# Input normalisation on GpSimd three strips ahead, and group averages in the key bank, in a two-layer window attention kernel

### What is the reference?

```python
def _gn(v, G=32, eps=1e-5):            # group norm over an image: 32 groups of 4 channels
    g = v.reshape(B_, H_, W_, G, C_ // G)
    m = jnp.mean(g, axis=(1, 2, 4), keepdims=True)
    s = jnp.var(g, axis=(1, 2, 4), keepdims=True)
    return ((g - m) / jnp.sqrt(s + eps)).reshape(v.shape)

# layer A: windows of 7 x 7 of the image rolled by 3, 4 heads of 32, a mask on the edge windows
# layer B: windows of 7 x 7 of the image as it lies, 4 heads of 32, a relative bias table
def conv(xn, w, b, pw, pb, table):
    xw = windows(xn)                                   # (windows, 49, 128)
    q, k, v = split(xw @ w + b)
    attn = softmax(q @ k.T * scale + table)
    return unwindows((attn @ v) @ pw + pb)

x = x + conv_A(_gn(x))                                 # x: (64, 56, 56, 128) float32
x = x + conv_B(_gn(x))
```

### What was edited?

Pool normalises the strip three steps ahead, between its low part and its probabilities, into the third of three buffers. The averages go to spare columns of the key bank and stand between values and attention on PE; the key projection now waits for the copies of the averages, and ACT makes these copies ahead of the outputs. The channel statistics go to the end of DVE's step.

```diff
-        body(u, *[step_at(u + k) for k in (-2, -1, 0, 1, 2)])
+        body(u, *[step_at(u + k) for k in (-2, -1, 0, 1, 2, 3)])
...
-        stat_cols = q_bank[:, TOK:TOK + 2]
+        stat_cols = k_bank[:, TOK:TOK + 2]
...
-        xn = [sb(f"xn{i}", [128, WINS * WPAD]) for i in range(2)]
+        xn = [sb(f"xn{i}", [128, WINS * WPAD]) for i in range(3)]
...
-        def group_averages(pe, step, before):
+        def group_averages(pe, step, nxt):
...
-                    if before is not None:
-                        at_least(pe, y_taken, before.n + 1)
+                    if nxt is not None:
+                        at_least(pe, k_copied, 2 * nxt.n + 2)
...
+            def normalise(st):                       # on Pool; DVE's own is taken out
+                s, strip = st.stream, st.strip
+                at_least(pool, v_done, st.n - 2)
+                img = strip // STRIPS
+                pool.wait_ge(stats_cur[s], img * 2 + 2)
+                if s == "B":
+                    pool.wait_ge(x1_padded, img * 3 + 3)
...
+                nc.gpsimd.tensor_scalar(dst, src, cur_mean[s][:, :], cur_rstd[s][:, :],
+                                        ALU.subtract, ALU.mult).then_inc(norm_done, 1)
...
+            normalise(step_at(0))
+            def step(u, before, prev, cur, nxt, after, later):      # Pool
+                if later is not None and later.strip % STRIPS == 0:
                     publish(later.stream, later.strip // STRIPS)
                 at_phase(cur, (SPREAD, PAD), statistics)
                 if after is not None:
                     low_part(after)
+                if later is not None:
+                    normalise(later)
                 if cur is not None:
                     normalise_probs(cur, 0)
                     normalise_probs(cur, 1)
...
                     exponentials(cur, 1)                            # ACT
+                at_phase(cur, (MEAN, VAR), stat_copy(act), order="BA")
                 if prev is not None:
                     take_outputs(prev, 0)
...
                     take_outputs(prev, 1)
-                at_phase(cur, (MEAN, VAR), stat_copy(act), order="BA")
...
-                if after is not None:                               # DVE
-                    normalise(after)
                 if cur is not None:
                     row_max(cur)
...
                 if before is not None:
                     add_residual(before)
-                at_phase(cur, (CHAN,), lambda phase, s, image: channel_stats(s, image))
...
                 if nxt is not None:
                     add_table(nxt)
+                at_phase(cur, (CHAN,), lambda phase, s, image: channel_stats(s, image))
...
                 if nxt is not None:                                 # PE
+                    at_phase(prev, (MEAN, VAR), stat_copied(pe))
                     at_least(pe, hi_done, nxt.n + 1)
                     project(nxt, k_bank, 1).then_inc(k_done, 1)
                     at_least(pe, y_taken, nxt.n - 3)
-                    at_phase(prev, (MEAN, VAR), stat_copied(pe))
                     project(nxt, q_bank, 0).then_inc(q_done, 1)
...
                 if nxt is not None:
                     values(nxt, prev)
+                group_averages(pe, cur, nxt)
                 if prev is not None:
                     attend(prev)
...
-                group_averages(pe, cur, before)
                 if nxt is not None:
                     scores()
```

More of the change, by code:

```diff
@@ L67, with __init__ @@
 class Step:
-    def __init__(self, n, stream, strip, parity, leads):
-        self.n, self.stream, self.strip, self.parity, self.leads = n, stream, strip, parity, leads
+    def __init__(self, n, stream, strip, leads):
+        self.n, self.stream, self.strip, self.leads = n, stream, strip, leads
         self.g = strip if stream == "A" else strip + LAG
@@ L79, in step_at @@
     if u < ALONE:
-        return Step(u, "A", u, u % 2, True)
+        return Step(u, "A", u, True)
     if u >= STEPS - ALONE:
-        return Step(u, "B", u - TOTAL, u % 2, True)
+        return Step(u, "B", u - TOTAL, True)
     k = (u - ALONE) // 2
     if u % 2 == 0:
-        return Step(u, "A", LAG + k, 0, True)
-    return Step(u, "B", k, 1, False)
+        return Step(u, "A", LAG + k, True)
+    return Step(u, "B", k, False)
 def step_number(stream, strip):
@@ L369, in _ @@
             sp.wait_ge(buffers_set, 1)
-            def step(u, before, prev, cur, nxt, after):
+            def step(u, before, prev, cur, nxt, after, later):
                 if cur is not None and cur.stream == "A" and cur.strip + LEAD < TOTAL:
@@ L394, in _ @@
             nc.gpsimd.memset(bias_tab[:, :], 0.0)
-            for buf in (xn[0], xn[1], probs[0], probs[1]):
+            for buf in (xn[0], xn[1], xn[2], probs[0], probs[1]):
                 shape = " ".join("abcdefg"[:len(buf.shape) - 1])
@@ L437, in publish @@
                     nc.gpsimd.tensor_tensor(to[:, :], of[:, :], zero[:, :], ALU.add).then_inc(stats_cur[s], 1)
+            def normalise(st):
[5 more added lines that the diff above has]
+                    pool.wait_ge(x1_padded, img * 3 + 3)
+                off = ring_at(strip)
+                start = SHIFT * PITCH + SHIFT if s == "A" else 0
+                v = rows(xr if s == "A" else x1r, off + start, 0)
+                src = bass.AP(v.tensor, v.offset, [v.ap[0], [WS, WINS], [PITCH, WS], [1, WS]])
+                dst = xn[st.n % 3][:, :].rearrange("p (w q) -> p w q", q=WPAD)[:, :, 0:N]\
+                    .rearrange("p w (i j) -> p w i j", j=WS)
+                nc.gpsimd.tensor_scalar(dst, src, cur_mean[s][:, :], cur_rstd[s][:, :],
+                                        ALU.subtract, ALU.mult).then_inc(norm_done, 1)
             def low_part(st):
@@ L443, in low_part @@
                 nc.gpsimd.tensor_tensor(
-                    xn_lo[:, :].rearrange("p (w q) -> p w q", q=N), windows_of(xn[st.parity]),
+                    xn_lo[:, :].rearrange("p (w q) -> p w q", q=N), windows_of(xn[st.n % 3]),
                     xn_hi[:, :].bitcast(F32).rearrange("p (w q) -> p w q", q=N), ALU.subtract).then_inc(lo_done, 1)
@@ L463, in _, with step @@
             publish("A", 0)
-            def step(u, before, prev, cur, nxt, after):
-                later = step_at(u + 3)
-                if later is not None and later.n > 0 and later.strip % STRIPS == 0:
+            normalise(step_at(0))
+            def step(u, before, prev, cur, nxt, after, later):
+                if later is not None and later.strip % STRIPS == 0:
                     publish(later.stream, later.strip // STRIPS)
@@ L524, in high_part @@
                 at_least(act, norm_done, st.n + 1)
-                nc.scalar.copy(xn_hi[:, :].rearrange("p (w q) -> p w q", q=N), windows_of(xn[st.parity]))\
+                nc.scalar.copy(xn_hi[:, :].rearrange("p (w q) -> p w q", q=N), windows_of(xn[st.n % 3]))\
                     .then_inc(hi_done, 1)
@@ L613, in _ @@
             dve.wait_ge(buffers_set, 1)
[L615 to L631, removed]
             def add_table(st):
@@ L703, in invert_sums, with step @@
                     .then_inc(sums_inverted, 1)
-            def step(u, before, prev, cur, nxt, after):
-                if after is not None:
-                    normalise(after)
+            def step(u, before, prev, cur, nxt, after, later):
                 if cur is not None:
@@ L787, in values @@
             def values(st, prev):
-                w, tokens = w_qkv[st.stream], xn[st.parity]
+                w, tokens = w_qkv[st.stream], xn[st.n % 3]
                 if prev is not None:
```

### What does the profiler show before the change?

The page is one execution under the profiler, slowest core; times in us unless marked ns, Lnnn a source line. Parts: engine busy times, 40 slices in busy tenths (PEclk is TensorE's granted clock), DMA queues, the critical chain, the costliest instruction groups (busy, mean ns, idle before and its releaser), DMA issues.

```text
span 754.4 us, 36355 instructions; the slowest of 8 cores (752.6 to 754.6 us)
## 1 busy us (share of the span) xinstructions
PE 721.5 (96%) x15440; PEld 619.3 (82%) x15440; DVE 711.4 (94%) x1478; ACT 652.9 (87%) x1442; POOL 367.9 (49%) x515
## 2 busy tenths in 40 slices
PE   5699999999999999999999999999999999999996
PEld 5578787878888888888888888888888888888884
DVE  4699999999999999999999999999999999999995
ACT  1588888989999899998999899998999989998994
POOL 2245464445554555445454545545554454555441
PEclk9899999999999999999999999999999999999998
DMA  8300120111110111110111110100000000001011
GB/s 235 108 3 3 38 66 3 48 31 42 51 46 26 48 38 38 47 46 26 47 40 42 42 46 29 36 25 24 14 25 24 17 22 25 24 25 46 35 46 44
DMA packets 22312, 30.56 MB, mean 41 GB/s; under 512 B 4823, under 2 KB 21000, under 8 KB 22152
## 3 DMA queue, kind: packets, MB, share of 16 engines
q1 hardware_dynamic: 21032, 27.85, 12.2%
q10 hardware_dynamic: 1120, 0.40, 0.2%
HBM read 15.36 MB, written 12.85 MB: 37 GB/s over the span
## 4 chain that ended last, share of the span: by engine, by line
DVE 46%; PE 44%; issue 7%; DMA 2%; POOL 1%; ACT 0%; ACTq 0%; SPq 0%
DVE sums L694 9%; DVE logits L663 9%; DVE neg_max L655 8%; PE low_banks L769 8%; PE low_banks L795 7%; DVE xn L630 7%; PE q_bank L823 7%; PE low_banks L781 6%; PE o_banks L811 6%; DVE low_banks L649 3%; PE k_bank L758 3%; DVE bn_A L582 3%; DVE low_banks L643 2%; DVE x1r L674 2%; DMA ident<-in_ident 1%
## 5 line engine op out<-in xcount | busy, mean ns | idle before, releaser
L453 POOL TENSOR_TENSOR probs<-probs,inv_sums 128x392 f32<-128x392 f32 x256 | 212.5, 852 | 208.6 <-DVE inv_sums L702 208.6
L443 POOL TENSOR_TENSOR xn_lo<-xn,xn_hi 128x392 fp32r<-128x392 f32 x128 | 120.8, 944 | 154.2 <-ACT xn_hi L525 153.6
L781 PE MATMUL low_banks<-ident,probs 113*113 113x113 f32 x1024 | 138.4, 270 | 8.0 <-POOL probs L453 5.6
L781 PEld LDWEIGHTS low_banks<-ident,probs 113*113 113x113 f32 x1024 | 125.2, 178 | 22.8 <-POOL probs L453 13.0
L694 DVE TENSOR_REDUCE sums<-probs 128x8 f32<-128x392 f32 x256 | 135.5, 529 | 3.4 <-ACT probs L493 1.3
L493 ACT ACTIVATE probs<-logits 128x392 f32<-128x392 f32 x256 | 126.8, 548 | 7.8 <-DVE logits L663 7.6
L501 ACT COPY probs_t<-low_banks 128x392 f32<-128x392 f32 x256 | 126.0, 493 | 7.1 <-PE low_banks L781 6.7
L663 DVE TENSOR_TENSOR logits<-low_banks,neg_max 128x392 f32<-128x392 f32 x256 | 130.7, 550 | 1.0
L769 PE MATMUL low_banks<-k_pair,q_t 64*49 64x98 f32 x4096 | 121.1, 251 | 2.4 <-DVE logits L663 1.0
L655 DVE TENSOR_REDUCE neg_max<-low_banks 128x16 f32<-128x784 f32 x128 | 123.1, 962 | 0.1
L506 ACT ACTIVATE k_pair<-k_bank,b_k_pair_A,one_head 128x392 f32<-128x392 f32 x128 | 89.0, 695 | 32.4 <-PE k_bank L761 31.8
(11 more groups left out here) (94 smaller groups left out, 1179.0 us busy)
## 6 DMA issues: line engine op xcount, KB each, us to landing
out<-y_t SPq DMA_DIRECT2D x64, 196.0 KB, 2.3
xr<-in_x SPq DMA_DIRECT2D x56, 206.5 KB, 3.3
xr<-in_x SPq DMA_DIRECT2D x8, 295.0 KB
bias_tab<-in_bias_rev SPq DMA_DIRECT2D x49, 0.8 KB
mask_tab<-in_mask SPq DMA_DIRECT2D x1, 392.0 KB, 4.9
w_qkv_B<-in_qkv_w_B SPq DMA_DIRECT2D x1, 192.0 KB, 6.5
w_qkv_A<-in_qkv_w_A ACTq DMA_DIRECT2D x1, 192.0 KB, 5.5
group_avg<-in_group ACTq DMA_DIRECT2D x1, 64.0 KB, 4.0
```

Source lines behind the costliest of these rows:

```text
L443: nc.gpsimd.tensor_tensor(xn_lo[:, :].rearrange("p (w q) -> p w q", q=N), windows_of(xn[st.parity]), xn_hi[:, :].bitcast(F32).rearrange("p ...
L453: nc.gpsimd.tensor_tensor(heads, heads, inv, ALU.mult).then_inc(probs_done, 1)
L781: last = nc.tensor.transpose(pt_banks[0:PAIR_ROWS, half, b * 128:b * 128 + PAIR_ROWS], probs[st.n % 2][0:PAIR_ROWS, 2 * half + h, 2 * pp:2 ...
```

### How long did it take before?

| | before |
|---|---|
| time, median of 3 runs | 758.33 us (757.02 to 759.23) |
| profiled execution, its own time | 757.2 us |
| its span, slowest core | 754.4 us (cores 752.6 to 754.6) |
| granted TensorE clock | 0.986 to 0.992 |
| busy PE / DVE / ACT / POOL | 721.5 / 711.4 / 652.9 / 367.9 us |
| chain that ended last | DVE 46%, PE 44%, issue 7%, DMA 2%, POOL 1% |
| in that chain: DVE xn L630 | 7% |

### Did it help?

The kernel now needs 1.7% less time.

The changed kernel takes 745.66 us (744.83 to 746.09, 4 runs) against 758.78 us for the kernel before: a ratio of 0.983, 95% interval 0.981 to 0.985. That is 13.1 us gained where 21 had been forecast, and 0.7 us outside the range. The profiled execution has a span of 741.8 us on its slowest core, 754.6 before. The time of a kernel is the median here of the runs in which all cores kept a granted clock of about 0.99. Beside the experiments the kernel before took 758.3 us (757.6 beside the last two).

What follows compares the result with a forecast made beforehand. DVE, without a gap, was taken to bound the steps, with PE's 5.40 us as the floor once relieved. Savings of 7.5, 8 and 5.5 us made 21 us: 737.5 us predicted, range 732 to 745 us.

Steps and rivals of the forecast that it cites:

- DVE's normalisation is mostly standing, 1.12 us in stream A: On DVE, the normalisation seems to stand until Pool's products end; moving it takes 1.12 us (A) or 0.52 us (B) away.
- Pool's pass costs 0.6 to 1.1 us and fits its gap: On Pool, normalising 392 elements takes 0.6 to 1.1 us and fits the 1.7 us idle before each pair of products.
- Three strips ahead nobody waits for it: On Pool, the normalisation done three strips ahead keeps no one waiting; no time of its own was given.
- The floor of a step is 5.40 us, not 5.3: In a mixed step, PE's own list with ACT's copy of the queries remains, so 5.40 us is the least.
- 84 mixed steps save 0.09 us each, 7.5 us: Between statistics, about 84 mixed steps fall from 5.49 to 5.40 us, 0.09 us each, 7.5 us in all.
- A alone saves 8 us: While stream A runs alone, DVE bound, 14 steps fall from 5.96 us to the floor, 0.56 us each, 8 us.
- B alone: While stream B runs alone, steps are at 5.40 us already, so no saving was forecast.
- The averages save 5.5 us: On PE, averages moved between values and attention save perhaps 0.35 us in each of 16 steps, 5.5 us.
- The sum of 21 us: Whole kernel: savings of 7.5 us in mixed steps, 8 us in A alone and 5.5 us from averages, giving 737.5 us.
- the slow side: Pool's normalisation takes over 2 us, products come 0.6 us later each step, kernel about 800 us; chance of slower 0.07.

Runs made afterwards that it cites:

- the last two: The changed kernel with Pool's normalisation only subtracting the mean, 737.87 us; the changed kernel with it using plain numbers 0 and 1, 740.44 us.

### Why was the prediction right in direction and short in size?

The main cause of the gain: DVE had no gap before the change, and its normalisation stood in the way longer than it worked (1.13 us in stream A, of which 0.48 us is work). Taking it off DVE gave 7.4 of the 13.1 us. The earlier averages, with the channel statistics moved to the end of DVE's step, gave 5.3 us. The main cause of the shortfall: on Pool the same pass takes 1.71 us, and it was put on the path from the rounded input to the products of probabilities. That made a new loop through Pool, which costs 8.7 us: with the pass one place earlier in Pool's list the kernel took 737.0 us instead of 745.7.

- **DVE's normalisation is mostly standing, 1.12 us in stream A.** Right. Before, it ended 0.21 to 0.23 us after Pool's products in 61 of the 64 strips of stream A and in 50 of the 64 of stream B. It took 1.1 us in 50 strips of stream A and 0.52 us where it began later, behind a table of full width (0.96 us), as in stream B. With the pass left on DVE but three strips ahead and placed where Pool had nothing running it took 0.48 us in both streams, and the kernel, averages included, took 742.9 us instead of 758.3. The SBUF — State Buffer page of the Trainium skill, section "Who interferes with whom", says that DVE and GpSimd share one pair of SBUF ports as an exclusive lock, which a `tensor_scalar` on DVE can need; the trace agrees, with 0.48 us clear of Pool and 1.13 us behind it.
- **Pool's pass costs 0.6 to 1.1 us and fits its gap.** This is the step that failed: the size of the pass, and with it the fit. The estimate took Pool's passes over two tensors (0.85 and 0.94 us) as a measure for a pass over one tensor with two operands per partition. That pass took 1.71 us. The gap was mis-sized too: 1.70 us in the kernel before, where DVE held the step, but 1.14 us once DVE was free (measured with the pass moved ahead of the low part). With the change the low part (0.94 us), the normalisation (1.70) and the products (1.66) run without a gap, the products start 0.46 us after the inverted sums are there (401.81 against 401.35), and the weights of PE's second transposes wait 0.20 us for them. The GPSIMD Engine Reference of the Trainium skill, section "Engine selection", has passes with one input at roughly line rate on this engine; here the measurement decides: 1.71 us for 392 elements, slower than the passes with two inputs. Which part of the instruction costs what was measured in the same place: 1.68 us reading 392 values in a row instead of in runs of 7 (743.2 us for the kernel), 1.56 us with the numbers 0 and 1 in place of mean and factor (740.4 us), 1.30 us with the subtraction alone (737.9 us). The last one fits: the kernel is within 1 us of the one with the whole pass out of the way.
- **Three strips ahead nobody waits for it.** Right as to the normalised strip: ACT, which rounds it, waited for it only at the start of the kernel. But it looked at the wrong consumer. Those who waited were behind the instruction in Pool's list. With the normalisation one place earlier in that list, in the gap in which Pool waits for the rounded input, and still at 1.71 us, the kernel took 737.0 us: 8.7 us from the order of two calls.
- **The floor of a step is 5.40 us, not 5.3.** Right. With the normalisation ahead of the low part the chain that ended last is 87% PE, and two successive steps take 10.81 us, where the change takes 10.93. So 5.47 us was not a floor of PE and ACT.
- **84 mixed steps save 0.09 us each, 7.5 us.** The total was met by luck, with a pass that fits. With the averages alone the 92 strips from number 19 to number 111 (counted from 0) took 507.9 us; with the change 505.3, so 2.6 us; with the normalisation ahead of the low part 500.4, so 7.5 us. But only about half of the 65 mixed steps away from the averages had taken 5.49 us, the others 5.40 already. In sum they took 355.0 us before, 356.1 with the change (1.1 us more) and 351.1 with the normalisation ahead of the low part (3.9 us less). The rest of the saving came from the 30 steps around the averages, 170.9 us with the averages alone and 166.3 us with DVE relieved as well, for which the forecast had no term.
- **A alone saves 8 us.** Too much. From the first residual to the 14th it was 5.6 us (78.7 to 73.1), of which the averages alone gave 0.9 (77.8); with the normalisation ahead of the low part it was 6.4 us, averages included. B alone had been put at no change and lost 0.9 us over 14 strips (75.8 to 76.7), again Pool's loop: 75.9 with the normalisation ahead of the low part.
- **The averages save 5.5 us.** Met in total: 5.3 us, with the moved channel statistics included. Of these, 3.1 us lie in the 30 mixed steps around the averages (173.9 to 170.9 us), which is 0.26 us for each of 12 averages where 0.35 had been forecast, and 0.9 us in A alone. A step with an average of means went from 6.16 to 5.72 us with the whole change. The remaining 1.3 us were not located.

The sum of 21 us was the gain of the kernel with the normalisation ahead of the low part (758.3 to 737.0), but in part by luck, as its terms missed in both directions. The range should have allowed for a pass on Pool at the edge of its gap: the slow side was priced only for over 2 us, with the delay of the products paid in full in each step. At 1.71 us the products stood 0.46 us behind the sums in the step shown, and the kernel lost 8.7 us in all, about 0.07 us in a step.

### What carries over to other kernels?

Before work is moved to an idle engine, time that very form of instruction there, with its count of operations and operands, and look for which of the engine's gaps it falls into: the sum of idle time (half the span here) says nothing if the pass stands between a late input and an awaited output. Measure the gap as it will be after the change: a wait for the engine that is relieved gets shorter, here from 1.70 to 1.14 us. An instruction whose end keeps the same distance from the end of another engine's (here 0.21 to 0.23 us behind Pool's in 111 of 128 strips) may be waiting, not working. Try another place in its own engine's list first: here that was worth as much as the move to the other engine (742.9 against 745.7 us). Count the steps that stand at the duration you mean to shorten; here about half of the mixed steps away from the averages did not.

### What did the runs show of the hardware that was not expected?

- A `tensor_scalar` on Pool over 128x392 fp32 took 1.71 us with two operations and two operands per partition, 1.56 us with two numbers and 1.30 us with one operation, while a `tensor_tensor` of the same size took 0.85 us (a product) and 0.94 us (a difference). Fewer input tensors were not cheaper.
- Breaking the read into 56 runs of 7 cost that instruction only 0.03 us.
- The same `tensor_scalar` on DVE took 0.48 us (median), between a third and a quarter of Pool's time, in the place where Pool had nothing running, and 1.13 us where it began beside Pool's products.
